# An audio tower on one core: order of the first loads, the crossing of weight maxima, and where the FFN weights are split

**Trace summary.** One profiled execution on the slowest core, in us unless ns is written; L12 is line 12 of the kernel. 1 busy time (PEld: TensorE's weight loads), 2 busy tenths in 40 slices (PEclk: granted clock), 3 DMA queues, 4 the chain that ended last, 5 costly groups with the idle time before them and its releaser, 6 DMA issues.

```text
span 1054.4 us, 27249 instructions
## 1 busy us (share of the span) xinstructions
PE 985.4 (93%) x8608; PEld 682.8 (65%) x8608; DVE 801.5 (76%) x2549; ACT 694.9 (66%) x1722; POOL 570.5 (54%) x964
## 2 busy tenths in 40 slices
PE   2569999999999999999998799999999999999997
PEld 2456777777777777777776455555565665655554
DVE  5458888888888888888888399776777777777676
ACT  0158899888898899889998643544444544444453
POOL 2375667776677767767763243444444444344443
PEclk9969999999999999999999899999999999999999
DMA  7245565655555555555533110010000000000001
GB/s 250 84 109 137 141 154 147 157 143 147 144 152 153 147 148 154 153 147 151 151 99 94 34 21 19 1 29 25 19 18 19 18 19 19 19 18 19 18 16 31
DMA packets 87788, 92.85 MB, mean 88 GB/s; under 512 B 33151, under 2 KB 78815, under 8 KB 87391
## 3 DMA queue, kind: packets, MB, share of 16 engines
q1 hardware_dynamic: 87647, 91.10, 32.8%
HBM read 43.79 MB, written 6.24 MB: 47 GB/s over the span
## 4 chain that ended last, share of the span: by engine, by line
PE 77%; DVE 8%; SPq 5%; DMA 4%; issue 3%; ACT 2%; POOL 0%; DVEq 0%; ACTq 0%; POOLq 0%
PE tok_b L1124 15%; PE s_bank L1124 13%; PE pool_b L1124 9%; PE max_b L1124 9%; PE lat_b_ L1124 7%; PE q_bank L1124 6%; PE ctx_b L1271 5%; PE ctx_b L1124 4%; PE turn_b L1124 4%; DMA q_b<-max_hlT 3%; SPq L307 2%; PE pool_b L1169 2%; DVE res L989 2%; PE turn_b L1282 2%; SPq L315 1%
## 5 line engine op out<-in xcount | busy, mean ns | idle before, releaser
L487 POOL TENSOR_TENSOR q_b<-q_b,q_a 128x254 f16<-128x254 f32 x288 | 186.4, 668 | 259.1 <-ACT q_a L678 259.1
L678 ACT ACTIVATE q_a<-q_b 128x254 f16<-128x254 f32 x288 | 115.6, 415 | 111.7 <-DVE q_b L977 111.7
L906 DVE TENSOR_REDUCE row_max<-max_b 127x4 f32<-127x508 f32 x192 | 130.4, 679 | 56.9 <-PE max_b L1124 56.4
L1124 PE MATMUL tok_b<-w_tok_s,xT 96*128 96x192 f32 (+1 forms) x512 | 123.3, 369 | 28.7 <-DMA xT<-in_x_t 25.0
L626 ACT ACTIVATE stage<-s_bank,exp_scale 127x508 f32<-127x508 f32 x192 | 129.6, 675 | 6.9 <-PE s_bank L1124 5.6
L977 DVE SCALAR_TENSOR_TENSOR q_b<-lat_b_,inner_scale,q_a 128x254 f32<-128x254 f32 x144 | 62.7, 477 | 89.6 <-ACT q_a L667 89.3
L667 ACT ACTIVATE q_a<-tok_b,power 128x508 f32<-128x508 f32 x72 | 49.2, 683 | 106.9 <-PE tok_b L1124 106.9
L1124 PEld LDWEIGHTS tok_b<-w_tok_s,xT 96*128 96x128 f32 (+1 forms) x512 | 89.3, 208 | 42.5 <-issue 22.8
L395 POOL TENSOR_TENSOR wins<-wins,win_e 127x768 f32<-127x768 f32 x64 | 93.8, 1466 | 12.0 <-ACT win_e L541 12.0
L1124 PE MATMUL s_bank<-q_a,lat_a 128*127 128x508 f16 x192 | 78.1, 407 | 11.6 <-ACT stage L626 5.6
L899 DVE TENSOR_TENSOR q_lows<-q_bank,q_pair 128x254 f16<-128x254 f32 x192 | 79.8, 416 | 11.3 <-ACT q_pair L606 7.7
(11 more groups left out here) (185 smaller groups left out, 3043.9 us busy)
## 6 DMA issues: line engine op xcount, KB each, us to landing
wins<-in_x SPq DMA_DIRECT2D x64, 384.0 KB, 3.5
q_a<-q_pair SPq DMA_DIRECT2D x256, 95.2 KB, 2.2
xT<-in_x_t SPq DMA_DIRECT2D x64, 192.0 KB, 3.0
q_b<-q_lows SPq DMA_DIRECT2D x128, 95.2 KB, 2.2
out<-res SPq DMA_DIRECT2D x15, 336.0 KB, 2.6
z2T<-in_w SPq DMA_DIRECT2D x2, 1728.0 KB, 8.7
q_pair<-z2T SPq DMA_DIRECT2D x32, 63.5 KB, 2.3
score<-score SPq DMA_DIRECT2D x64, 1.0 KB
```

The lines of the kernel that those rows point to most:

```text
L487: pool.tensor_tensor(inner_lo[:, half_, part], inner[:, half_, part], inner_hi[:, half_, part], ALU.subtract).then_inc(s["inner_lo_done"], 1)
L678: act.activation(inner_hi[:, half_, part], inner[:, half_, part], ACT.Copy).then_inc(s["inner_hi_done"], 1)
L906: dve.tensor_reduce(row_max[:, n % 2, :].rearrange("p (a q) -> p q a", a=2)[:, 2 * u:2 * u + 2, :], max_bank[0:P, 0:UW].rearrange("p (q a ...
L1124: return pe.matmul(out_, lhsT, rhs, start=start, stop=stop)
```

**Timings so far.**

| what | value |
|---|---|
| median of three runs | 1054.84 us (1054.79 to 1056.95) |
| the profiled execution, its own time | 1056.18 us |
| its span in the trace | 1054.4 us |
| mean granted TensorE clock | 0.987 of full speed |
| TensorE matmul busy | 985.4 us (93%) |
| VectorE busy | 801.5 us (76%) |
| ScalarE busy | 694.9 us (66%) |
| GpSimd busy | 570.5 us (54%) |

**Computes.**

```python
# token stage: x is (64, 256, 192)
A = tanh(x @ W_w.T + W_b + b)
scores = A @ V_w[0] + V_b[0]
idx = arange(0, 253, 2)[:, None] + arange(4)          # 127 windows of 4 frames
w = softmax(scores[:, idx], -1)
h = einsum('bpl,bplt->bpt', w, x[:, idx]) @ P_w.T + P_b

# attention
z = layernorm(h)
latent = z @ basis_w.T                                 # rank 64
head_mats = core / 12 + head_residual - mean(head_residual, 0)
probs = softmax(einsum('bnr,hrs,bms->bhnm', latent, head_mats, latent) / 8, -1)
h = h + heads_joined(probs @ split_heads(z @ value_w.T + value_b))

# FFN
z = layernorm(h)
weights, indices = _gate(z, gate_weight, gate_bias)    # two of eight experts
y = sum over experts e of cw[:, e] * ((silu(z @ w1[e].T) * (z @ w3[e].T)) @ w2[e].T)
h = h + y + (silu(z @ sw1.T) * (z @ sw3.T)) @ sw2.T
```

**Change tried.**

- SyncE's order of loads: token weights, then the first sample, the rest of the token parameters, the first frames, the heads, the second sample, the attention parameters, the second frames. The first token matmul waits for one of GpSimd's memsets instead of ten.
- The attention maxima cross the partitions on TensorE: a transpose of the four columns, a maximum along the free axis on VectorE, a diagonal, and a matmul with ones that spreads it.
- The FFN weights are loaded from ScalarE's queue in steps 3, 4 and 6. VectorE takes their maxima in nine chunks in steps 7 to 15; the maxima cross by two transfers on SyncE's queue, in steps 17 and 19. No `partition_all_reduce` is left.
- GpSimd makes the high parts, in 29 pieces in steps 21 to 49; VectorE makes the low parts in 21 pieces in steps 23 to 47.
- The copies of normed tokens that overwrite the raw weights wait for those pieces.

```diff
-HEADS_MADE, ATTN_SPLIT, HEADS_SPLIT = 0, 2, 3
-W1_MAX, W3_MAX, W2_MAX, FFN_MAX, FFN_SCALES = 1, 2, 3, 4, 5
-HI_SPLITS = {6: ("w2",), 7: (("w1", 0),), 8: (("w1", 1), ("w1", 2)), 9: (("w3", 0),),
-             10: (("w3", 1),), 11: (("w3", 2),)}
-LO_SPLITS = {7: "w2", 8: ("w1", 0), 9: ("w1", 1), 10: ("w3", 0), 11: ("w3", 1)}
+HEADS_MADE, AMAX_SPREAD, ATTN_SPLIT, HEADS_SPLIT = 1, 2, 3, 4
+LOADS = {3: "w2", 4: "w3", 6: "w1"}
+CHUNKS = {7: ("w2", 0), 8: ("w2", 1), 9: ("w2", 2), 10: ("w3", 0), 11: ("w3", 1), 12: ("w3", 2),
+          13: ("w1", 0), 14: ("w1", 1), 15: ("w1", 2)}
+FFN_MAX, FFN_ROW, FFN_TOP, FFN_ALL, FFN_SCALES = 16, 17, 18, 19, 20
+HI_SPLITS = {21 + m: ("w2", m) for m in range(5)}
+HI_SPLITS.update({26 + m: ("w3", m) for m in range(12)})
+HI_SPLITS.update({38 + m: ("w1", m) for m in range(12)})
+LO_SPLITS = {23 + m: ("w2", m) for m in range(5)}
+LO_SPLITS.update({28 + m + m // 4 * 4: ("w3", m) for m in range(8)})
+LO_SPLITS.update({40 + m: ("w1", m) for m in range(8)})
+OVERWRITES = {18: (5, 5), 27: (17, 13), 45: (29, 21)}
 # SyncE
-            (all parameters, twelve loads, ahead of the first sample)
+            for dst, src in ((w_tok_s[:], w_tok), (b_tok_s[96:128, :], b_tok)):
+                sp.dma_start(dst, src).then_inc(s["tok_params"], 16)
+            load_tokens(0)
+            for dst, src in ((v_tok_s[:], v_tok), (vb_s[:], vb_tok), (eye_s[:], eye)):
+                sp.dma_start(dst, src).then_inc(s["tok_params"], 16)
+            load_frames(0)
+            sp.dma_start(head_raw, head_res).then_inc(s["head_params"], 16)
+            sp.dma_start(core_raw, core).then_inc(s["head_params"], 16)
+            load_tokens(1)
+            for dst, src in ((attn_raw, attn_w), (gate_raw[:], gate_w)):
+                sp.dma_start(dst, src).then_inc(s["attn_params"], 16)
+            sp.dma_start(p_tok_s[:], p_tok).then_inc(s["attn_params"], 16)
+            for dst, src in ((value_b[:], attn_vb), (gate_bias[:], gate_b)):
+                sp.dma_start(dst, src).then_inc(s["attn_params"], 16)
+            load_frames(1)
...
+                if it == FFN_ROW:
+                    sp.wait_ge(s["ffn_amax"], 10)
+                    sp.dma_start(amax_row[:].rearrange("o (p c) -> o p c", c=3), amax[:, W1:NSC]
+                                 ).then_inc(s["ffn_rows"], 16)
+                if it == FFN_ALL:
+                    sp.wait_ge(s["ffn_top"], 1)
+                    sp.dma_start(amax_all[:, W1:NSC], amax_top_ffn[:].unsqueeze(1).to_broadcast([1, 128, 3])
+                                 ).then_inc(s["ffn_all"], 16)
 # GpSimd
-            pool.wait_ge(s["amax_part"], 1)
-            pool.partition_all_reduce(amax_all[:, 0:4], amax[:, 0:4], 128,
-                                      bass.bass_isa.ReduceOp.absmax).then_inc(s["amax_done"], 1)
...
-                if is_number(it, FFN_MAX):
-                    pool.wait_ge(s["amax_part"], 4)
-                    pool.partition_all_reduce(amax_all[:, W1:NSC], amax[:, W1:NSC], 128,
-                                              bass.bass_isa.ReduceOp.absmax).then_inc(s["amax_done"], 1)
+                if it in HI_SPLITS:
+                    name, m = HI_SPLITS[it]
+                    pool.wait_ge(s["ffn_scaled"], 1)
...
+                        (c, raw, hi, lo), tile = ffn[name], m // 4
+                        cols = slice(m % 4 * FW // 12, (m % 4 + 1) * FW // 12)
+                        pool.tensor_scalar(hi[:, tile, cols], raw[:, tile, cols], inverse[:, c:c + 1], None,
+                                           ALU.mult).then_inc(s["ffn_hi"], 1)
 # ScalarE
-                for part in HI_SPLITS.get(it, ()) if isinstance(it, int) else ():
...
-                        act.activation(hi[:, part[1], :], raw[:, part[1], :], ACT.Copy,
-                                       scale=inverse[:, c:c + 1]).then_inc(s["ffn_hi"], 1)
+                part = LOADS.get(it)
+                if part == "w2":
+                    act.dma_start(w2_raw, w2).then_inc(s["w2_params"], 16)
...
 # VectorE
+            def measure_attn():
+                dve.wait_ge(s["attn_params"], 16 * 5)
...
+            def spread_amax():
+                dve.wait_ge(s["amaxT_psum"], 1)
+                link(dve.tensor_reduce(amax_top[:], s_bank[0:4, 0:128], AX.X, ALU.max))
+                link(dve.tensor_scalar(amax_top[:], amax_top[:], 2.0 ** -100, None, ALU.max))
+                link(dve.tensor_scalar(amax_top[:].bitcast(I32), amax_top[:].bitcast(I32), 0x7F800000, None,
+                                       ALU.bitwise_and))
+                dve.tensor_tensor(amax_diag[:], eye_s[0:4, 0:4], amax_top[:].to_broadcast([4, 4]),
+                                  ALU.mult).then_inc(s["amax_diag"], 1)
...
+            def measure(name, m):
+                dve.wait_ge(s[f"{name}_params"], 16)
...
+                dve.tensor_reduce(amax_ffn[:, col:col + 1], src, AX.XY, ALU.max,
+                                  apply_absolute_value=True).then_inc(s["ffn_amax"], 1)
 # TensorE
-                            pe.wait_ge(s["consts"], 10)
+                            pe.wait_ge(s["consts"], 1)
+            def spread_amax():
+                pe.wait_ge(s["consts"], 11)
+                pe.wait_ge(s["amax_part"], 1)
+                pe.transpose(s_bank[0:4, 0:128], amax[:, 0:4], eye_s[:]).then_inc(s["amaxT_psum"], 1)
+                pe.wait_ge(s["amax_diag"], 1)
+                mm(s_bank[:, 128:132], ones_row[:], amax_diag[:]).then_inc(s["amax_psum"], 1)
```

More of the change, by code:

```diff
@@ L82, in upto @@
     return min(n, B - 1) + 1
-def is_number(it, which):
-    return isinstance(it, int) and it == which
 def walk(step):
@@ L146, in audio_tower @@
         amax_all = sb("amax_all", [128, NSC])
+        amax_ffn = sb("amax_ffn", [128, 9])
+        amax_row = sb("amax_row", [1, 3 * 128])
+        amax_top = sb("amax_top", [4, 1])
+        amax_top_ffn = sb("amax_top_ffn", [1, 3])
+        amax_diag = sb("amax_diag", [4, 4])
+        ones_row = sb("ones_row", [4, 128])
         power = sb("power", [128, NSC])
@@ L233, in audio_tower @@
             "tok_params", "attn_params", "head_params", "w1_params", "w3_params", "w2_params",
-            "amax_part", "amax_done", "prep", "consts", "tok_ready", "attn_ready", "heads_ready", "ffn_scaled",
+            "amax_part", "amaxT_psum", "amax_diag", "amax_psum", "ffn_amax", "ffn_rows", "ffn_top", "ffn_all", "prep", "consts", "tok_ready", "attn_ready", "heads_ready", "ffn_scaled",
             "ffn_hi", "ffn_lo", "zd_in0", "zd_in1", "zd_in2",
@@ L262, in _ @@
         def _(sp):
[L263 to L270, removed]
             def load_tokens(n):
@@ L323, in spread_max @@
                                  max_hlT[:, n % 2, :]).then_inc(s[f"max_rows{n % RING}"], 16)
+            for dst, src in ((w_tok_s[:], w_tok), (b_tok_s[96:128, :], b_tok)):
[13 more added lines that the diff above has]
+            load_frames(1)
             def step(it):
-                load_tokens(it)
+                if it >= 2:
+                    load_tokens(it)
                 spread_hi(it - 8)
                 spread_lo(it - 8)
-                load_frames(it - 1)
+                if it >= 3:
+                    load_frames(it - 1)
                 spread_max(it - 8)
@@ L381, in _ @@
                     (q_b[R:128, :, :], 0.0), (lat_b[R:128, :, :], 0.0), (lat_b[R:R + 2, :, :], SHIFT),
-                    (eps[:], 1e-5), (minus_half[:], -0.5), (lat_d[:], 0.0), (mv[:], 1.0))):
+                    (eps[:], 1e-5), (minus_half[:], -0.5), (lat_d[:], 0.0), (mv[:], 1.0),
+                    (ones_row[:], 1.0))):
                 pool.memset(place, value).then_inc(s["consts"], 1)
                 pool.wait_ge(s["consts"], m + 1)
-            pool.wait_ge(s["amax_part"], 1)
-            pool.partition_all_reduce(amax_all[:, 0:4], amax[:, 0:4], 128,
-                                      bass.bass_isa.ReduceOp.absmax).then_inc(s["amax_done"], 1)
             def weigh(n):
@@ L500, in step @@
                 weigh(it - 2)
-                if is_number(it, FFN_MAX):
-                    pool.wait_ge(s["amax_part"], 4)
-                    pool.partition_all_reduce(amax_all[:, W1:NSC], amax[:, W1:NSC], 128,
-                                              bass.bass_isa.ReduceOp.absmax).then_inc(s["amax_done"], 1)
+                if it in HI_SPLITS:
+                    name, m = HI_SPLITS[it]
+                    pool.wait_ge(s["ffn_scaled"], 1)
+                    if name == "w2":
+                        part = slice(2 * m, min(2 * m + 2, NE))
+                        pool.tensor_scalar(w2_hi[:, part, :], w2_raw[:, part, :], inverse[:, W2:W2 + 1], None,
+                                           ALU.mult).then_inc(s["ffn_hi"], 1)
+                    else:
+                        (c, raw, hi, lo), tile = ffn[name], m // 4
+                        cols = slice(m % 4 * FW // 12, (m % 4 + 1) * FW // 12)
+                        pool.tensor_scalar(hi[:, tile, cols], raw[:, tile, cols], inverse[:, c:c + 1], None,
```

(88 more changed lines are left out.)

**After the run.** New time over old: 0.9896, so faster.

The changed kernel takes 1044.40 us (median of six runs, 1043.33 to 1047.57) against 1055.89 us (six runs, 1054.73 to 1058.84) for the kernel before: a ratio of 0.9896, 95% interval 0.9875 to 0.9917, or 11.5 us less. The profiled execution is the slowest of the six, at 1047.57 us with a span of 1045.8 us, so the trace shows 8.6 us of the gain and not all of it.

What follows compares the result with a forecast made beforehand. The prediction took the pipeline fill up to the seventh tanh, then TensorE from step 15, as the bound. It summed 14 us saved in the fill plus 2 minus 2 to 14, forecasting 1040 us, between 1028 and 1049.

Steps and rivals of the forecast that it cites:

- 14 us by the seventh tanh: At the end of the pipeline fill: the seventh tanh should start near 49 us instead of 63, 14 saved.
- The limit is the fill, then TensorE: Whole kernel: waits, loads and small work set the first seven steps; from step 15 TensorE limits, busy 99.55 of 100 us.
- GpSimd's second reduction: minus 7: In the fill: the gap from that reduction's start at 45.07 us to GpSimd's next work at 52.38 goes, minus 7.
- The sample's load ahead of the parameters: minus 5: At the start: with the sample third in the queue, the first token matmul starts near 6 us, not 11.34; minus 5.
- The FFN weights off the queue: minus 5: In the first steps: 4.4 MB of weights leave the queue's front and VectorE's maxima up to 2.54 us leave; minus 5.
- the attention maxima's crossing on TensorE: plus 3: In step 2: the new crossing through TensorE and two waits on VectorE add 3 us.
- TensorE's idle time in steps 7 to 11: 2 us won: Steps 7 to 11: about 2 us of TensorE idle, while ScalarE and VectorE split weights, come back.
- Most hides, and I charge 2: Steps 7 to 49: moved maxima and splits mostly hide in VectorE's 17% and GpSimd's 28% free time; 2 us charged.
- The way to the other side: Full steps: some 50 pieces and nine maxima stretch their steps in full, 32 us, giving 1073 us; slower had chance 0.07.

**Why the prediction was right, and where its sum was wrong.**

The changed kernel took 0.9896 of the time before, 1055.89 to 1044.40 us, with 1040 forecast. The main cause of the gain is one operation: GpSimd's reduction of the FFN maxima across partitions. With that alone replaced by two transfers, and nothing else of the change made, the kernel took 0.9876 of the time before (0.9846 to 0.9906), as much as the whole change with 0.9896 (0.9875 to 0.9917). The other parts shorten the fill further, but give that back in the full steps.

The forecast summed the gain at ScalarE's tanhs, of which there is one for each sample: 14 us by the seventh tanh, where the fill was taken to end, plus 2 in the next steps, minus 2 in the full steps, 14 in all. In the traces it was 17.2 plus 3.7 minus 12.5, and 8.5 us were left at the forty-ninth tanh, 8.6 at the last (the traced run of the changed kernel is the slowest of its six). The direction was forecast rightly, and so was the place of the gain, the fill. That the time came out near the forecast is in part luck: the first two terms were 4.9 us too small and the last 10.5 us too small, and they bear on the sum in opposite directions.

**The limit is the fill, then TensorE.** Right for the kernel before, where TensorE is busy 99.55 of 100 us in the full steps and most of them take 8.0 us. The time from the last tanh to the end is 522.6 us in both, so what is gained at the last tanh is gained at the end.

**GpSimd's second reduction: minus 7.** Right in kind, too small. The trace shows the call as 0.39 us, and the forecast took the hole from its start to GpSimd's next work, 45.07 to 52.38 us. GpSimd's work before it had ended at 38.95, and VectorE's maxima that it reads were done at 37.00, so GpSimd was held for 13.4 us. In the kernel before:

```profile
37.48 1.47 POOL L395 TENSOR_TENSOR wins<-wins,win_e 127x768 f32<-127x768 f32 x1 [0.79 <-ACT win_e L541]
```

With the reduction alone replaced, the seventh tanh came 10.0 us earlier (53.00 instead of 62.98), not 7. The Trainium skill (GPSIMD Engine Reference, Instruction dispatch) says that the first call to a freshly loaded library routine pays a code load of about 6 us that no instruction of the profile shows. This trace agrees that the time is unseen; it differs in that the second such call of the program held GpSimd too, for 13.4 us. Behind the first call, put back into the changed kernel, 8.2 us are seen. What fills that time is not shown.

**The sample's load ahead of the parameters: minus 5.** The first token matmul starts 4.1 us earlier in the changed kernel (7.20 and 11.34). As a term of its own it was wrong: the order of loads alone gave 0.9988 (0.9972 to 1.0004), since the third sample still stood behind the weights and GpSimd was still held.

**The FFN weights off the queue: minus 5, and the attention maxima's crossing on TensorE: plus 3.** These are not separate terms. Two holds ran side by side in the early fill: the third sample's load behind the weights, and GpSimd in its first reduction, until 26.8 us in the run that put it back. Taking away one leaves the other. With both left, the old order of loads too, and only the second reduction gone, the seventh tanh came at 53.00 us. With the order of loads and both crossings new, but the weights on the old queue, it came at 52.25 us; with the weights moved but the attention reduction put back, at 51.88; with all of it, at 45.77. Putting that reduction back cost 7.8 us of the whole time (0.9970 against 0.9896), so the crossing, charged plus 3, was a gain. The seventh tanh came out 17.2 us early where the sum said 14, from terms that were each off.

**TensorE's idle time in steps 7 to 11: 2 us won.** Right in kind: the lead grew by 3.7 us from the seventh tanh to the thirteenth (17.2 to 20.9). These six intervals took 50.5 us in the changed kernel, 54.3 in the kernel before, and 55.5 in the changed kernel with the weights loaded and split as before.

**"Most hides, and I charge 2", of the maxima and splits moved into the full steps: this step failed.** The full steps gave 12.5 us back, from 20.9 us at the thirteenth tanh to 8.5 at the forty-ninth. I read how much of a step VectorE has free, 17%, and not where. Most of its free time, 12.3 of 17.5 us between 300 and 400 us in the kernel before, is one hole in each step, of 0.95 us, ahead of the second block's maxima; the low pieces stood behind these maxima, between the data that TensorE had just delivered and the third block's maxima, which TensorE waits for next. The 21 steps with a low piece took 8.55 us on average, 0.5 us more than the 8.0 of most steps, and 7.9 us more in all than the same steps before, some of which are slower too. With the same pieces moved ahead of the second block's maxima the kernel took 0.9818 (0.9787 to 0.9849), 8.2 us less, and these steps took 8.13 us. The chunks of maxima stood at the same place, and their steps for samples 13 to 16 took 8.62 us in the changed kernel. That they cost by their place is likely but not shown: moving them as well gave 0.9783 (0.9759 to 0.9807), which the intervals do not part from 0.9818. The sum had no term for the scales of the FFN weights, which VectorE now makes in a full step: that step took 9.74 us and not 8.14, and 8.15 where the changed kernel was given the old loads and splits, and with them scales in the fill.

**The way to the other side: every piece stretches its step, 32 us.** Half of its mechanism was real: VectorE's pieces did stretch their steps. GpSimd's 29 pieces, 1.0 to 1.3 us each for most, cost nothing that shows: of the eight steps with such a piece alone six took 8.0 us, and the other two were such as the kernel before has as well. So it was 12.5 us and not 32.

**What moving the FFN weights' loads and splits is worth.** Nothing that can be measured, as it stands. With the FFN weights loaded and split as before, the rest of the change kept, the kernel took 0.9872 of the time before (0.9842 to 0.9903), against 0.9896: 6.5 us later at the seventh tanh, 1.0 later at the last.

**What to carry to other kernels.**

Read a library call by the hole on its engine, from the end of the work before it to the start of the work behind it: 0.39 us in the trace was 13.4 us of a held engine here. When work is moved into steps that are full, ask in which hole of the step it will run, and put it ahead of the operation for whose data the engine waits there; a free share of 17% does not say. When two delays run side by side, an experiment that removes one shows next to nothing for it, so price them together.

**What the runs showed of the hardware that was not expected.**

- `PARTITION_ALL_REDUCE` on three or four columns is recorded as 0.39 to 0.40 us, but with the second call GpSimd does nothing else from 38.95 to 52.38 us. In the changed kernel with the first call put back there are 8.2 us between its record and the next work of GpSimd. The transpose, the maximum and the spreading matmul that replace the first call take from 17.99 to 19.88 us on TensorE and VectorE.
- A low piece of 288 columns takes 0.84 us (median of 16), though one of 1152 columns took 1.41 to 1.59 us in the kernel before. All 16 such pieces in the changed kernel, and all 16 in the kernel with the pieces moved, end 0.30 to 0.32 us after the end of a GpSimd operation with two inputs that ran beside them; the piece at 348.46 us is one, beside a subtraction that runs to 348.99. For two pieces of 384 columns the distance is 0.41 us, for the one of 192 columns 0.21. The Trainium skill (SBUF — State Buffer, Two separate sides) says that VectorE with two SBUF inputs and a GpSimd operation that reads SBUF exclude each other for a whole instruction. These traces agree where GpSimd's operation has two inputs. A piece of 384 columns at 187.13 us, beside a GpSimd multiplication with one input, ended only 0.23 us after it. No run took GpSimd's operation away.
- Runs of the changed kernel differ with the mean granted TensorE clock: 1047.57 and 1047.19 us at 0.987 and 0.989, 1043.33 to 1044.56 us at 0.994 to 0.996. Runs of the kernel before do not follow it as closely (1054.96 us at 0.988, 1057.76 at 0.996). In the traces the clock stands at its lower level, 1.2 GHz, from 50 to about 70 us in the kernel before, where TensorE did nothing from 46.9 to 54.1 us, and in the changed one from 36 to about 49 us, where TensorE had run 0.46 us of matmuls from 33 to 36 us, and again from 60 to about 63 us, where it had run none from 58 to 59 us. No run isolates what that costs.
